# Gate and up products of four expert layers in three float32r passes

### What does this kernel compute?

```python
# levels 0, 2 and 3 (g: routing gate of the token for the expert, 0 when not chosen)
y += g * ((silu(x @ W_gate) * (x @ W_up)) @ W_down)
# level 1
xe = x * eg + eb
x2 = clip(xe @ W2 + b2, -20, 20)
hidden = clip((xe @ W1 + b1) * (x2 * sigmoid(x2)), -1e4, 1e4)
y += g * clip(hidden @ Wo + bo, -1e4, 1e4)
```

### What was edited?

Tokens and the gate and up weights are split into a high part (a copy to float32r on ACT) and a low part (the difference, on DVE or POOL), and each gate and up product becomes three float32r matmuls into one bank: high x high, high x low, low x high. The down product stays float32. In `run_experts` the tokens are split once at the start of the layer, weights once per expert in two buffers, and the routing gate multiplies the silu on POOL, unit by unit, in place of the tokens. In `run_clipped_experts` the scaled tokens of each expert are split as well, on ACT and POOL during the expert before; the first expert's low parts are made by DVE. `half` and `gate_up` are new views of the weights.

```diff
--- before.py
+++ after.py
@@ -1839,6 +1839,12 @@
+    def half(self, e, which):
+        return self.raw[:, e % self.buffers, which * self.H:(which + 1) * self.H]
+
+    def gate_up(self, e):
+        return self.raw[:, e % self.buffers, 0:2 * self.H]
+
     def load(self, sp, e):
@@ -1851,7 +1857,7 @@
-def run_experts(nc, g, name, x, gates, experts, hidden, W, gate_index, base=None, resident=None, shared=False):
+def run_experts(nc, g, name, x, gates, experts, hidden, W, gate_index, base=None, resident=None):
@@ -1861,20 +1867,28 @@
     with Phase(nc, name) as ph:
-        chunk = resident or W.chunk
-        gx = ph.sb("gx", [P, GB, N])
+        chunk, pair_of = resident or (W.chunk, W.gate_up)
+        xh, xl = (ph.sb(n, [P, N], F32R) for n in ("xh", "xl"))
+        wh, wl = (ph.sb(n, [P, 2, 2 * hidden], F32R) for n in ("wh", "wl"))
+        gate = ph.sb("gate", [P, GB, N])
         sg, h = ph.sb("sg", [P, SB, TB]), ph.sb("h", [P, HB, TB])
...
         gate_loaded = [ph.sem(f"gate_loaded{k}") for k in range(GB)]
-        names = ("gated_pool", "gated_dve", "g_full", "u_full", "silu_done", "h_ready", "h_used", "summed")
+        names = ("x_high", "x_low", "w_high", "w_low", "g_full", "u_full", "silu_done", "gated", "h_ready", "h_used", "summed")
         s = {n: ph.sem(n) for n in names}
-        pool_blocks = NBLK - 1 if shared else NBLK
         def block(b):
             return slice(b * TB, (b + 1) * TB)
+
+        def product(out, which, e, c, b):
+            at = slice(which * hidden + c * P, which * hidden + (c + 1) * P)
+            high, low = wh[:, e % 2, at], wl[:, e % 2, at]
+            nc.tensor.matmul(out, high, xh[:, block(b)], start=True, stop=False, skip_group_check=True)
+            nc.tensor.matmul(out, high, xl[:, block(b)], start=False, stop=False, skip_group_check=True)
+            return nc.tensor.matmul(out, low, xh[:, block(b)], start=False, stop=True, skip_group_check=True)
@@ -1882,8 +1896,8 @@
                     if e >= GB:
-                        sp.wait_ge(s["u_full"], U * (e - GB + 1))
-                    sp.dma_start(gx[:, k, :], gates[e:e + 1, :].partition_broadcast(P).rearrange("p o n -> p (o n)")).then_inc(gate_loaded[k], 16)
+                        sp.wait_ge(s["gated"], U * (e - GB + 1))
+                    sp.dma_start(gate[:, k, :], gates[e:e + 1, :].partition_broadcast(P).rearrange("p o n -> p (o n)")).then_inc(gate_loaded[k], 16)
                     if W and e >= WB:
@@ -1892,19 +1906,21 @@
             def _(pe):
                 def gate_up(n):
                     e, b, c = n // U, n % U // NH, n % NH
+                    if n % U == 0:
+                        pe.wait_ge(s["w_low"], e + 1)
+                    if e == 0 and c == 0:
+                        pe.wait_ge(s["x_low"], b + 1)
+                    if n >= 2:
+                        pe.wait_ge(s["silu_done"], n - 1)
+                    product(G[n % 2][:, 0:TB], 0, e, c, b).then_inc(s["g_full"], 1)
+                    if n >= 2:
+                        pe.wait_ge(s["h_ready"], n - 1)
+                    product(UP[n % 2][:, 0:TB], 1, e, c, b).then_inc(s["u_full"], 1)
+
+                def down(n):
+                    e, b, c = n // U, n % U // NH, n % NH
                     if n % U == 0 and W:
                         pe.wait_ge(W.loaded[e % WB], 48 * (e // WB + 1))
-                    if n >= 2:
-                        pe.wait_ge(s["h_ready"], n - 1)
-                    nc.tensor.matmul(G[n % 2][:, 0:TB], chunk(0, e, c), x[:, block(b)], start=True, stop=True).then_inc(s["g_full"], 1)
-                    if c == 0 and b < pool_blocks:
-                        pe.wait_ge(s["gated_pool"], pool_blocks * e + b + 1)
-                    elif c == 0:
-                        pe.wait_ge(s["gated_dve"], e + 1)
-                    nc.tensor.matmul(UP[n % 2][:, 0:TB], chunk(1, e, c), gx[:, e % GB, block(b)], start=True, stop=True).then_inc(s["u_full"], 1)
-
-                def down(n):
-                    e, b, c = n // U, n % U // NH, n % NH
                     pe.wait_ge(s["h_ready"], n + 1)
@@ -1917,39 +1933,52 @@
             def _(act):
+                def weights_high(e):
+                    if W:
+                        act.wait_ge(W.loaded[e % WB], 48 * (e // WB + 1))
+                    if e >= 2:
+                        act.wait_ge(s["u_full"], U * (e - 1))
+                    nc.scalar.activation(wh[:, e % 2, :], pair_of(e), ACT.Copy).then_inc(s["w_high"], 1)
+
+                weights_high(0)
+                for b in range(NBLK):
+                    nc.scalar.activation(xh[:, block(b)], x[:, block(b)], ACT.Copy).then_inc(s["x_high"], 1)
                 for n in range(TOTAL):
...
                     nc.scalar.activation(sg[:, n % SB, :], G[n % 2][:, 0:TB], ACT.Silu).then_inc(s["silu_done"], 1)
+                    if n % U == 0 and n // U + 1 < E:
+                        weights_high(n // U + 1)
...
             def _(pool):
-                for e in range(E):
-                    pool.wait_ge(gate_loaded[e % GB], 16 * (e // GB + 1))
-                    for b in range(pool_blocks):
-                        xe = gx[:, e % GB, block(b)]
-                        nc.gpsimd.tensor_tensor(xe, xe, x[:, block(b)], ALU.mult).then_inc(s["gated_pool"], 1)
+                for n in range(TOTAL):
+                    e, b = n // U, n % U // NH
+                    if n % U == 0:
+                        pool.wait_ge(gate_loaded[e % GB], 16 * (e // GB + 1))
+                    pool.wait_ge(s["silu_done"], n + 1)
+                    part = sg[:, n % SB, :]
+                    nc.gpsimd.tensor_tensor(part, part, gate[:, e % GB, block(b)], ALU.mult).then_inc(s["gated"], 1)
...
             def _(dve):
-                def gate_last(e):
-                    dve.wait_ge(gate_loaded[e % GB], 16 * (e // GB + 1))
-                    xe = gx[:, e % GB, block(NBLK - 1)]
-                    nc.vector.tensor_tensor(xe, xe, x[:, block(NBLK - 1)], ALU.mult).then_inc(s["gated_dve"], 1)
-
-                if shared:
-                    gate_last(0)
-                    gate_last(1)
+                def weights_low(e):
+                    dve.wait_ge(s["w_high"], e + 1)
+                    nc.vector.tensor_tensor(wl[:, e % 2, :], pair_of(e), wh[:, e % 2, :].bitcast(F32), ALU.subtract).then_inc(s["w_low"], 1)
+
+                weights_low(0)
+                for b in range(NBLK):
+                    dve.wait_ge(s["x_high"], b + 1)
+                    nc.vector.tensor_tensor(xl[:, block(b)], x[:, block(b)], xh[:, block(b)].bitcast(F32), ALU.subtract).then_inc(s["x_low"], 1)
                 for n in range(TOTAL):
-                    e = n // U
-                    dve.wait_ge(s["silu_done"], n + 1)
+                    dve.wait_ge(s["gated"], n + 1)
                     dve.wait_ge(s["u_full"], n + 1)
...
                     nc.vector.tensor_tensor(h[:, n % HB, :], sg[:, n % SB, :], UP[n % 2][:, 0:TB], ALU.mult).then_inc(s["h_ready"], 1)
-                    if shared and n % U == 0 and e + 2 < E:
-                        gate_last(e + 2)
+                    if n % U == 0 and n // U + 1 < E:
+                        weights_low(n // U + 1)
                 for b in range(NBLK):
@@ -1970,7 +1999,9 @@
         low, high = ph.sb("low", [P, E, NH]), ph.sb("high", [P, E, NH])
-        xe = ph.sb("xe", [P, 2, N])
+        xe = ph.sb("xe", [P, N])
+        xh, xl = (ph.sb(n, [P, 2, N], F32R) for n in ("xh", "xl"))
+        wh, wl = (ph.sb(n, [P, 2, 2, hidden], F32R) for n in ("wh", "wl"))
         gate = ph.sb("gate", [P, 2, N])
@@ -1980,7 +2011,7 @@
         gate_loaded = [ph.sem(f"gate_loaded{k}") for k in range(2)]
-        names = ("bounded", "scaled", "g_full", "g_clipped", "silu_done", "u_full", "h_raw", "h_ready", "h_used", "y_clipped", "y_out", "added")
+        names = ("bounded", "scaled", "x_high", "x_low", "w_high", "w_low", "x_low_first", "w_low_first", "g_full", "g_clipped", "silu_done", "u_full", "h_raw", "h_ready", "h_used", "y_clipped", "y_out", "added")
         s = {n: ph.sem(n) for n in names}
@@ -1988,6 +2019,19 @@
         def place(n):
             return n // U, n % U // NH, n % NH
+
+        def product(out, which, e, c, b):
+            at = slice(c * P, (c + 1) * P)
+            whole, rest = wh[:, e % 2, which, at], wl[:, e % 2, which, at]
+            nc.tensor.matmul(out, whole, xh[:, e % 2, block(b)], start=True, stop=False, skip_group_check=True)
+            nc.tensor.matmul(out, whole, xl[:, e % 2, block(b)], start=False, stop=False, skip_group_check=True)
+            return nc.tensor.matmul(out, rest, xh[:, e % 2, block(b)], start=False, stop=True, skip_group_check=True)
+
+        def subtract_x(engine, e, b):
+            return engine.tensor_tensor(xl[:, e % 2, block(b)], xe[:, block(b)], xh[:, e % 2, block(b)].bitcast(F32), ALU.subtract)
+
+        def subtract_w(engine, e, which):
```

(73 more changed lines are left out.)

### Where does the old version spend its time?

The page is one execution under the profiler, slowest core; times in us unless marked ns, Lnnn a source line. Parts: engine busy times, 40 slices in busy tenths (PEclk is TensorE's granted clock), DMA queues, the critical chain, the costliest instruction groups (busy, mean ns, idle before and its releaser), DMA issues. The chain is left out here.

```text
span 2262.5 us, 29387 instructions
## 1 busy us (share of the span) xinstructions
PE 2098.3 (93%) x10930; PEld 1357.2 (60%) x10930; DVE 1115.0 (49%) x1911; ACT 699.2 (31%) x1413; POOL 773.5 (34%) x765
## 2 busy tenths in 40 slices
PE   5998998998789999888999999799999999998898
PEld 3765555888655555544548995555554666677454
DVE  2442222898347777667777552333333333444223
ACT  2442223787122222244003332122222332221221
POOL 0003200776024444332455441233441344452410
PEclk9997999999689999999996556799999999999899
DMA  7962201000101110000000000233331322211200
GB/s 294 386 253 85 70 31 39 1 0 0 31 34 36 55 60 31 17 1 1 31 0 1 0 0 0 84 126 131 119 120 65 148 83 82 83 56 56 99 33 17
DMA packets 49949, 156.03 MB, mean 69 GB/s; under 512 B 4423, under 2 KB 27060, under 8 KB 49188
## 3 DMA queue, kind: packets, MB, share of 16 engines
q1 hardware_dynamic: 49828, 154.43, 18.7%
HBM read 153.10 MB, written 1.32 MB: 68 GB/s over the span
## 5 line engine op out<-in xcount | busy, mean ns | idle before, releaser
L1950 DVE TENSOR_TENSOR f_h<-f_sg,f_U 128x448 f32<-128x448 f32 x256 | 159.1, 621 | 407.8 <-PE f_U L1904 386.1
L1932 POOL TENSOR_TENSOR f_gx<-f_gx,HT 128x448 f32<-128x448 f32 x160 | 188.8, 1211 | 438.4 <-DMA f_gx<-gates 438.4
L1924 ACT ACTIVATE f_sg<-f_G 128x448 f32<-128x448 f32 x256 | 139.3, 544 | 449.0 <-PE f_G L1899 449.0
L2424 POOL TENSOR_SCALAR x_v<-x_v 125x512 f32<-125x512 f32 x96 | 139.8, 1484 | 144.0 <-DVE x_v L2571 144.0
L2038 ACT ACTIVATE f_sg<-f_zc,f1w_vec 128x448 f32<-128x448 f32 x128 | 85.5, 668 | 202.6 <-DVE f_zc L2048 202.6
L2048 DVE TENSOR_SCALAR f_zc<-f_G,f_low,f_high 128x448 f32<-128x448 f32 x128 | 95.1, 743 | 83.7 <-PE f_G L2012 83.7
L2101 POOL TENSOR_SCALAR f_h<-f_h 128x448 f32<-128x448 f32 x128 | 71.6, 559 | 166.4 <-DVE f_h L2056 166.4
L2571 DVE TENSOR_TENSOR x_v<-x_kv,x_bvb 125x512 f32<-125x512 f32 x96 | 66.4, 692 | 125.5 <-PE x_kv L2461 125.5
L1899 PE MATMUL f_G<-HT,f2h_raw 128*128 128x448 f32 x256 | 118.8, 546 | 4.4 <-PEq L50 4.4
L1904 PE MATMUL f_U<-f_gx,f2h_raw 128*128 128x448 f32 x256 | 118.6, 545 | 4.2 <-POOL f_gx L1932 4.2
L2012 PE MATMUL f_G<-f_xe,f1w_raw 128*128 128x448 f32 x256 | 118.0, 543 | 2.4 <-POOL f_xe L2096 2.4
(11 more groups left out here) (426 smaller groups left out, 4110.1 us busy)
## 6 DMA issues: line engine op xcount, KB each, us to landing
x_ctxT<-in_ctxT_dram SPq DMA_DIRECT2D x32, 1500.0 KB, 11.0
f_gx<-gates SPq DMA_DIRECT2D x48, 896.0 KB, 4.7
x_ctx<-in_ctx_rows_dram SPq DMA_DIRECT2D x16, 1536.0 KB, 10.8
f_gate<-gates SPq DMA_DIRECT2D x8, 896.0 KB, 6.9
f1w_raw<-in_L_ffn_W_dram SPq DMA_DIRECT2D x16, 256.0 KB, 2.9
f2h_raw<-in_L_ffn_W_up_dram SPq DMA_DIRECT2D x64, 64.0 KB, 1.9
f0w_raw<-in_L_ffn_W_dram SPq DMA_DIRECT2D x24, 128.0 KB, 2.2
f3w_WT<-in_f_weights_dram SPq DMA_DIRECT2D x2, 1536.0 KB, 9.0
```

What stands on the lines that cost most here:

```text
L1924: nc.scalar.activation(sg[:, n % SB, :], G[n % 2][:, 0:TB], ACT.Silu).then_inc(s["silu_done"], 1)
L1932: nc.gpsimd.tensor_tensor(xe, xe, x[:, block(b)], ALU.mult).then_inc(s["gated_pool"], 1)
L1950: nc.vector.tensor_tensor(h[:, n % HB, :], sg[:, n % SB, :], UP[n % 2][:, 0:TB], ALU.mult).then_inc(s["h_ready"], 1)
L2424: nc.gpsimd.tensor_scalar(vm, vm, 0.0, None, ALU.max).then_inc(s["vals_ready"], 1)
```

### What were the times without the change?

| | |
|---|---|
| median of 3 runs | 2260.1 us (2259.66 to 2268.09) |
| profiled execution, its own time | 2264.31 us |
| its span | 2262.5 us |
| PE busy | 2098.3 us (93%) |
| DVE busy | 1115.0 us (49%) |
| POOL busy | 773.5 us (34%) |
| ACT busy | 699.2 us (31%) |
| mean granted TensorE clock | 0.913 |

### What did the forecast say?

The prediction took PE to bound all four expert layers. From 2260 us it took 147 for cheaper passes and added 9 for layer 1 and 12 for splits and drain, 2134 us; it predicted 2135 us, 2110 to 2185.

### What happened to the run time?

The edit saved 4.7% of the run time.

The kernel takes 2152.2 us (median of 4, 2150.71 to 2156.49) against 2259.9 us for the kernel before (median of 4; the table ahead has three of them): ratio 0.9525, 95% interval 0.9491 to 0.9559, so 108 us less. The profiled execution has a span of 2150.9 us at a mean granted clock of 0.910.

A forecast was written before the change was run, and what follows sets the result against it.

The forecast's parts named there:

- PE bounds the expert layers: In all four expert layers PE was taken as the limit, busy 287.00 of 287 us in layer 1.
- A float32r pass streams like a bfloat16 pass, 0.188 us, so 768 products save 147 us: Gate and up products: three passes cost 0.564 us in place of 0.755, saving 768 x 0.191 = 147 us.
- the other case that the prediction named: Gate and up products: a float32r pass takes 0.378 us, a product 1.13, the kernel 2562 us; chance of slower 0.11.
- The rest keeps up in layers 0, 2 and 3: The silu, POOL and DVE chain, near 2.9 us, fits within PE's six products, about 3.8 us; unit 1.88 us.
- Layer 1 runs at 1.95 us a unit and loses 9 us to DVE: In layer 1 DVE alternates with PE and ACT; 1.95 us a unit loses about 128 x 0.07 = 9 us.
- Splits at the start and one POOL step at the drain cost 12 us: Splits before each layer's first product, 2 us, and one POOL step more at the drain, 1 us; in all 12.

### Why was the prediction right?

**The main cause.** Each gate and up product, before one float32 matmul of 0.750 us, became three float32r passes of 0.201 us, 0.603 us together, on an engine (PE) that was full before and after. With all else of the change kept and the three passes put back to one float32 product, the kernel took 2260.9 us (one run) against 2152.2 us: the passes are worth 109 us, or 106 us when each of the two is set against the kernel before as it ran beside it, as much as the whole gain of 108 us. The pace of a unit in the traces gives 111 us without those runs. The other two parts of the change nearly cancel: moving the gate multiply alone made the kernel before 16 us faster (2262.9 to 2247.0 us, interval 11 to 21 us), and the splits cost 14 us on top of it (2247.0 to 2260.9 us).

Step by step:

- *PE bounds the expert layers.* Right. PE is busy 230.00 of 230 us in the middle of layer 2 after the change, as it was 270.00 of 270 before, and its units start evenly 1.96 us apart. That is why a cheaper product went through to the end of the kernel at full value.
- *A float32r pass streams like a bfloat16 pass, 0.188 us, so 768 products save 147 us.* The direction and the order of size were right, and this is the term that was mis-sized. That float32r keeps bfloat16's pace was assumed, with no measurement of float32r behind it; the other case that the prediction named, a pass as slow as a float32 record (0.378 us) and a time of 2562 us, was excluded by no measurement either and did not come. A pass costs 0.201 us and 768 products saved 109 us. With the split operands held in bfloat16 the same three passes took 0.189 us each and the kernel 2120.0 us, so the bfloat16 matmul of the kernel before was read rightly; float32r costs 0.012 us more. It looks little beside 0.188, but three of them are charged against a product's saving of 0.19 us, and a fifth of the saving is gone, some 30 us in all. Another 4 us is the float32 product, priced at 0.755 us where it takes 0.750: the stretch of layer 1 that it was read from begins at a lower granted clock (0.78 and then 0.60 in its first 5 us). The Trainium skill (TensorE: Matmul & The Clock Gate, Back-to-back issue gap) gives the gap of an isolated matmul of N columns at the full clock as N/2.4 + 2.5 ns, which makes 189 ns at 448, an estimate from that page. The bfloat16 passes, here in a full stream, agree with 0.189 us; the float32r passes with 0.201 us do not.
- *The rest keeps up in layers 0, 2 and 3.* Right. The chain silu, gate multiply on POOL, product on DVE fits: in the middle of these layers PE was never without work, at 1.955 us a unit.
- *Layer 1 runs at 1.95 us a unit and loses 9 us to DVE.* The forecast pace was near (1.971 us), but the 9 us were counted from a unit of 1.88 us, which no layer reached: beside layer 2 it loses 128 x 0.016 = 2 us. Nor does it look bound by DVE, which is busy 201.66 of 240 us with PE busy 240.00: PE's starts show a longer step only once per expert, six in 650 to 870 us with 0.06 to 0.08 us each, and the rest of the 2 us is spread evenly. A limit is not far, though: with two of three passes on 384 columns one unit of each expert in layer 1 started 0.55 us late, and a unit there took 1.896 us on average against 1.853 us in layer 2. The wait of PE that the trace names there is that of down products for h from POOL, the line below (1.8 us in all, six times in 640 to 860 us); what kept POOL was not tested.

```profile
PE f_Y L2073 <- POOL f_h L2185: 1.8, 6, 0.3
```

- *Splits at the start and one POOL step at the drain cost 12 us.* The splits did cost 14 us. PE's first gate product of layers 0, 2 and 3 waits 18.5 us in all for the tokens' low part, where it had waited 12.8 us. The prediction missed the other side: before, the first up product waited another 11.8 us in three layers for gated tokens, and the gate move took that away, 16 us in all with its POOL step at the drain counted in. Start and end together came to a gain of about 2 us, which is within the noise of these runs, in place of 12 of loss.

With the measured terms the sum is 2260 - 109 + 14 - 16 = 2149 us. That is no test of the account, since the three terms are differences between the same few runs; what is left to 2152.2 us is the 3 us between the two times of the kernel before. The forecast was helped by luck: the passes were credited with 38 us too much, the two losses that did not come (9 and 12 us) made part of it good, and 2135 us was 17 us off.

**A theory that fell.** In the trace the float32r weight load is a record of 0.188 us where bfloat16's is 0.098, and its loads follow each other with hardly a gap, so the load looked like the limit of a 0.201 us pass. It is not: with two of three passes on 384 columns the kernel fell to 2113.8 us, with 320 columns to 2067.4 us, and a narrow pass there took 0.145 us, less than the load's own record. By the Trainium skill (TensorE: Matmul & The Clock Gate, Weight-path perf modes) the fast weight load is on when there are 128 weights and the input type is not FP32; the traces agree, with records of 0.098 us in bfloat16 and 0.190 us in float32, and float32r's 0.188 us stands with float32. Even so the load stays hidden behind the matmul. The extra 0.011 to 0.016 us of a float32r pass fits neither a fixed part nor a share that grows with its columns, and at a granted clock of 1.2 GHz it is gone: passes of 448 columns start 0.374 us apart there, in float32r as in bfloat16, where a fixed 0.012 us would make 0.385 and columns 7% slower 0.40. What it is stays open.

### What carries over to other kernels?

When TensorE is full, price an operand format by the time between the starts of its passes in the middle of a layer, not by the length of a record, and multiply a small doubt by the number of passes before trusting the difference: 0.012 us a pass took a fifth of the saving here. Three float32r passes are cheaper than one float32 matmul of 448 columns (0.603 against 0.750 us), provided that other engines have room for the splits. Look at the first product of a layer as well: an operand that waits for a transfer is better applied further down the chain, and that alone was worth 16 us (11 to 21) in three layers.

### What did the runs show of the hardware?

- Spacing of passes in a full stream at whole clock, 448 columns: float32r 0.201 us, bfloat16 0.189 us, float32 0.750 us in two records of 0.375 us.
- At a granted clock of 1.2 GHz the extra is gone. At the start of layer 0, where the granted clock is half of the full one (0.50 in the first line), the float32r passes of the kernel after start 0.37 to 0.38 us apart, and 448 columns at 1.2 GHz are 0.373 us. The bfloat16 passes of that place start as far apart (seven spacings from 204.85 to 207.47 us, 0.374 us each):

```profile
206.80:209.00 2.20, 2.19 (x6) 1.98 (x7) 1.46 (x3) 2.17 (x3) 0.00 (x0) 0.50 0.99 384
207.31 0.57 PE L1890 MATMUL f_G<-f_xl,f_wh 128*128 128x448 f32 x1
207.69 0.57 PE L1891 MATMUL f_G<-f_xh,f_wl 128*128 128x448 f32 x1
208.06 0.57 PE L1889 MATMUL f_U<-f_xh,f_wh 128*128 128x448 f32 x1
208.44 0.57 PE L1890 MATMUL f_U<-f_xl,f_wh 128*128 128x448 f32 x1
208.81 0.57 PE L1891 MATMUL f_U<-f_xh,f_wl 128*128 128x448 f32 x1
```

- A float32r weight load is recorded with 0.187 to 0.190 us at whole clock, twice bfloat16's 0.098 us, and passes of 0.145 us still hid it.
